# A three-bank ring for scores and transposes, with the split of the maxima and the normalising of outputs on GpSimd

### What does this kernel compute?

```python
xn = layernorm(x)                      # x: 8 x 512 x 256
q  = xn @ Wq.T + bq + 4 * (xn @ Aq.T @ Bq.T)     # v alike, k without the extra term
weights = softmax(q @ k.T / 4)         # 16 heads of 16, 512 x 512 for each
attn = (weights @ v) @ Wo.T + bo
moe  = sum over the best 2 of 8 experts of w_e * down_e(silu(gate_e(xn)) * up_e(xn))
out  = x + attn + moe
```

### What was edited?

- The bank `misc` becomes a third bank of `st_ps`. `score_t`, MT, OT, NT and WO take the three banks in turn in the order of their issue; before each, TensorE waits for the entry that held the bank before.
- The maxima are split into a high and a low part on GpSimd (`split_max`), both parts are transposed at once, and ScalarE copies the result out of the bank. Before, VectorE split them after the transpose.
- OT is copied out by ScalarE; VectorE takes the reciprocals from that copy (`denominators`), and GpSimd multiplies (`divide_out`). Before, VectorE did both from the bank.
- WO goes in two uses of 512 columns instead of four of 256. NT moves to unit 1.

```diff
 PLAN = {
-    (0, 1): ["MT"], (0, 3): ["OT"], (0, 5): ["NT0"], (0, 7): ["NT1"],
-    (1, 1): ["MT"], (1, 3): ["OT"], (1, 4): ["WO0"], (1, 5): ["WO1"], (1, 6): ["WO2"], (1, 7): ["WO3"],
-    (2, 1): ["MT"], (2, 3): ["OT"],
-    (3, 1): ["MT"], (3, 3): ["OT"],
+    (0, 1): ["MT"], (0, 2): ["OT"],
+    (1, 0): ["NT0"], (1, 1): ["NT1", "MT"], (1, 2): ["OT"], (1, 4): ["WO0"], (1, 6): ["WO1"],
+    (2, 1): ["MT"], (2, 2): ["OT"],
+    (3, 1): ["MT"], (3, 2): ["OT"],
 }
...
+RING_BANK = {entry: n % RING for n, entry in enumerate(ring_order("mid"))}
...
             def use(b, kind, g, name):
...
                 if name == "MT":
-                    u1, par = (0, 0) if kind == "start" else (G * b + g + 1, (g + 1) % 2)
-                    pe.wait_ge(max_done, NP * (u1 + 1))
-                    last = pe.transpose(bank[0:NS, 0:P], nmax[:, par, :, :].rearrange("p r k -> p (r k)"), ident)
+                    u1 = 0 if kind == "start" else G * b + g + 1
+                    pe.wait_ge(mt_split, u1 + 1)
+                    pe.transpose(bank[0:2 * NS, 0:P], nmax_split[:, :, :].rearrange("p l k -> p (l k)").bitcast(F32), ident)\
+                      .then_inc(mt_full, 1)
...
-            def score_t(u, g, n):
+            def score_t(b, kind, g, n):
...
-                wait_if(pe, exp_done, NS * u + (n - 1))
-                pe.matmul(st_ps[:, r, :], stack[rows, g, 1, T * j + P * t:T * j + P * t + P],
+                ring_turn(b, kind, (g, n))
+                pe.matmul(st_ps[:, RING_BANK[(g, n)], :], stack[rows, g, 1, T * j + P * t:T * j + P * t + P],
...
+            def split_max(u, par):
+
+                pool.wait_ge(max_done, NP * u + NP)
+                wait_if(pool, mt_full, u)
+                settle(pool)
+                src = nmax[:, par, :, :].rearrange("p r k -> p (r k)")
+                pool.tensor_copy(nmax_split[:, 0, :], src).then_inc(mt_chain, 1)
+                pool.wait_ge(mt_chain, u + 1)
+                pool.tensor_tensor(nmax_split[:, 1, :], src, nmax_split[:, 0, :].bitcast(F32), ALU.subtract).then_inc(mt_split, 1)
+
+            def divide_out(w, gw):
+
+                pool.wait_ge(rden_done, w + 1)
+                settle(pool)
+                o4 = ot_sb[:, :].rearrange("p (t h n) -> p t h n", t=TT, h=HG)
+                dst = on[:, :, D * HG * gw:D * HG * gw + D * HG].rearrange("p t (h d) -> p t h d", h=HG)
+                pool.tensor_tensor(dst, o4[:, :, :, 0:D], rden[:, :, :, :].to_broadcast([P, TT, HG, D]), ALU.mult).then_inc(ot_free, 1)
...
             def attention(b, kind):
+                u = G * b
+                if kind != "first":
+                    split_max(u + 1, 1)
+                    divide_out(u - 1, G - 1)
                 place_v(b, G - 1)
                 gather(b)
+                split_max(u + 2, 0)
+                divide_out(u, 0)
                 if kind != "last":
                     place_v(b + 1, 0)
+                split_max(u + 3, 1)
+                divide_out(u + 1, 1)
+                if kind != "last":
                     place_v(b + 1, 1)
                 combine(b)
                 if kind != "last":
+                    split_max(u + 4, 0)
+                divide_out(u + 2, 2)
+                if kind != "last":
                     place_v(b + 1, 2)
```

More of the change, by code:

```diff
@@ L52 @@
 PLAN = {
-    (0, 1): ["MT"], (0, 3): ["OT"], (0, 5): ["NT0"], (0, 7): ["NT1"],
-    (1, 1): ["MT"], (1, 3): ["OT"], (1, 4): ["WO0"], (1, 5): ["WO1"], (1, 6): ["WO2"], (1, 7): ["WO3"],
-    (2, 1): ["MT"], (2, 3): ["OT"],
-    (3, 1): ["MT"], (3, 3): ["OT"],
-}
-EPI = ["OT", "NT0", "NT1", "WO0", "WO1", "WO2", "WO3"]
-LAST_BATCH = {"NT0", "NT1", "WO0", "WO1", "WO2", "WO3"}
+    (0, 1): ["MT"], (0, 2): ["OT"],
+    (1, 0): ["NT0"], (1, 1): ["NT1", "MT"], (1, 2): ["OT"], (1, 4): ["WO0"], (1, 6): ["WO1"],
+    (2, 1): ["MT"], (2, 2): ["OT"],
+    (3, 1): ["MT"], (3, 2): ["OT"],
+}
+EPI = ["OT", "NT0", "NT1", "WO0", "WO1"]
+LAST_BATCH = {"NT0", "NT1", "WO0", "WO1"}
+RING = 3
 def uses(kind, g, i):
@@ L73, in uses, with ring_order, ring_before @@
     return out
[L76 to L86, removed]
-    if kind == "first":
[L88 to L94, removed]
+def ring_order(kind):
+    out = []
+    for g in range(G):
+        for i in range(STEPS):
+            out += [(g, 2 * i), (g, 2 * i + 1)] + [(g, name) for name in uses(kind, g, i)]
+    return out
+RING_BANK = {entry: n % RING for n, entry in enumerate(ring_order("mid"))}
+if len(RING_BANK) % RING == 1:
+    RING_BANK[ring_order("mid")[-1]] = 1
+def ring_before(kind, entry):
+    here = ring_order(kind)
+    for other in reversed(here[:here.index(entry)]):
+        if RING_BANK[other] == RING_BANK[entry]:
+            return other, 0
+    if kind == "first":
+        return None, 0
+    for other in reversed(ring_order("mid")):
+        if RING_BANK[other] == RING_BANK[entry]:
+            return other, 1
 def lora_attention_moe(nc, x, wqT, wkT, wvT, woT, bq, bk, bv, bo, aq, bqT, av, bvT, rw, rb, wg, wu, wd, cst, out):
@@ L193, in lora_attention_moe @@
         nmax = sb("nmax", [P, 2, 2, NP])
-        nmax_hi = sb("nmax_hi", [NS, P], F32R)
-        nmax_lo = sb("nmax_lo", [NS, P], F32R)
+        nmax_split = sb("nmax_split", [P, 2, 2 * NP], F32R)
+        nmax_rows = sb("nmax_rows", [2 * NS, P], F32R)
+        ot_sb = sb("ot_sb", [P, T])
+        rden = sb("rden", [P, TT, HG, 1])
         o_sb = work[:, 0:T]
@@ L201, in lora_attention_moe @@
         yb = work[:, 5 * T + TT * C:5 * T + 3 * TT * C].rearrange("p (k c) -> p k c", k=2 * TT)
-        rden = sb("rden", [P, TT, HG, 1])
         pos_g = sb("pos_g", [P, 2 * TT], I32)
@@ L220, in lora_attention_moe, with bank_of @@
         s_ps = ctx.enter_context(nc.psum_tensor("s_ps", [P, 4, T], F32))
-        st_ps = ctx.enter_context(nc.psum_tensor("st_ps", [P, 2, T], F32))
+        st_ps = ctx.enter_context(nc.psum_tensor("st_ps", [P, RING, T], F32))
         o_ps = ctx.enter_context(nc.psum_tensor("o_ps", [P, T], F32))
-        misc = ctx.enter_context(nc.psum_tensor("misc", [P, T], F32))
-        p_ps, a_xt_ps, v_ps = s_ps[:, 0:2, :], s_ps[:, 2:4, :], st_ps
+        misc = st_ps[:, 2, :]
+        p_ps, a_xt_ps, v_ps = s_ps[:, 0:2, :], s_ps[:, 2:4, :], st_ps[:, 0:2, :]
         rt_ps, rk_ps = o_ps, misc
         prep_ps = [misc, o_ps, p_ps[:, 0, :], p_ps[:, 1, :]]
[L229 to L236, removed]
+        gu_ps, dn_ps, xt_ps, ht_ps = s_ps[:, 0:2, :], s_ps[:, 2:4, :], st_ps[:, 0:2, :], [o_ps, misc]
+        epi_banks = {"OT": misc, "NT0": s_ps[:, 0, :], "NT1": s_ps[:, 1, :], "WO0": s_ps[:, 2, :], "WO1": s_ps[:, 3, :]}
+        def bank_of(kind, g, name):
+            if kind == "start":
+                return misc
+            return epi_banks[name] if kind == "epi" else st_ps[:, RING_BANK[(g, name)], :]
         w_in, staged_in, whi_done, wlo_done = sems("w_in", "staged_in", "whi_done", "wlo_done")
@@ L256, in lora_attention_moe @@
         ht_full, hT_done, dn_full, y_done = sems("ht_full", "hT_done", "dn_full", "y_done")
-        misc_full, misc_free = sems("misc_full", "misc_free")
+        mt_full, ot_full, nt_full, wo_full = sems("mt_full", "ot_full", "nt_full", "wo_full")
+        mt_free, ot_free, nt_free, wo_free = sems("mt_free", "ot_free", "nt_free", "wo_free")
         stack_in = [sem(f"stack_in{g}") for g in range(G)]
@@ L261, in lora_attention_moe @@
         av_done, vst_in, vaug_done, osb_ready = sems("av_done", "vst_in", "vaug_done", "osb_ready")
-        mt_chain, ot_chain = sems("mt_chain", "ot_chain")
+        mt_chain, mt_split, ot_copied, rden_done = sems("mt_chain", "mt_split", "ot_copied", "rden_done")
         posg_done, wg_done, yb_in, comb_chain, comb_done = sems("posg_done", "wg_done", "yb_in", "comb_chain", "comb_done")
@@ L369, in load_stack, with load_max @@
                         sp.dma_start(dst, src).then_inc(stack_in[g], 16)
-            def load_max(b, g, freed):
-                sp.wait_ge(misc_free, freed)
+            def load_max(b, g):
+                sp.wait_ge(mt_free, G * b + g + 1)
                 for r in range(2):
-                    for row, src in ((64 * r + SROWS, nmax_hi), (64 * r + SROWS + 1, nmax_lo)):
+                    for part in range(2):
+                        row, at = 64 * r + SROWS + part, NS * part + NP * r
                         sp.dma_start(stack[row:row + 1, g, 0, :].bitcast(F32).rearrange("p (k q) -> p k q", k=NP),
-                                     src[NP * r:NP * r + NP, :].bitcast(F32)).then_inc(max_in[g], 16)
+                                     nmax_rows[at:at + NP, :].bitcast(F32)).then_inc(max_in[g], 16)
             load_x(0, 0)
@@ L458, in expert_step @@
                 if c == -2:
-                    load_max(0, 0, 1)
+                    load_max(0, 0)
                 if c >= 1:
@@ L479, in load_res, with store_out @@
                 sp.dma_start(res, rows_of(x, d)).then_inc(res_in, 16)
-            def store_out(d, freed):
-                sp.wait_ge(misc_free, freed)
```

(106 more changed lines are left out.)

### What does the profiler show before the change?

The page is one execution under the profiler, slowest core; times in us unless marked ns, Lnnn a source line. Parts: engine busy times, 40 slices in busy tenths (PEclk is TensorE's granted clock), DMA queues, the critical chain, the costliest instruction groups (busy, mean ns, idle before and its releaser), DMA issues.

```text
span 881.9 us, 18655 instructions
## 1 busy us (share of the span) xinstructions
PE 785.2 (89%) x5074; PEld 444.6 (50%) x5075; DVE 604.8 (69%) x1257; ACT 424.1 (48%) x865; POOL 256.4 (29%) x311
## 2 busy tenths in 40 slices
PE   3867677674799999996799999999999999999997
PEld 2644444451688888885333443433434334343343
DVE  5655545447477777774688888788887878878841
ACT  0222222220233333332257767677676776767764
POOL 4354444333000000000035305308053170531713
PEclk9988888886799999999569999999999999999999
DMA  5377777676333333336353524445335453454310
GB/s 185 110 229 215 222 219 202 199 204 207 94 102 101 103 101 105 101 101 138 90 104 81 144 63 98 117 111 129 76 97 119 110 134 70 97 122 106 85 50 24
DMA packets 86200, 109.43 MB, mean 124 GB/s; under 512 B 12276, under 2 KB 61462, under 8 KB 86166
## 3 DMA queue, kind: packets, MB, share of 16 engines
q1 hardware_dynamic: 79446, 91.71, 38.1%
q0 software_dynamic: 6144, 16.79, 7.7%
q10 hardware_dynamic: 576, 0.52, 0.2%
HBM read 63.36 MB, written 45.09 MB: 123 GB/s over the span
## 4 chain that ended last, share of the span: by engine, by line
PE 71%; DMA 15%; DVE 5%; SPq 5%; ACT 2%; issue 2%; POOL 0%; ACTq 0%; POOLq 0%; DVEq 0%
PE st_ps L717 18%; PE s_ps L673 17%; PE o_ps L729 16%; DMA qk_scr<-qk_lo 14%; PE s_ps L629 7%; PE misc L620 3%; PE misc L612 2%; PE st_ps L657 2%; SPq L354 2%; SPq L369 2%; DVE qk_lo L916 1%; ACT qk_hi L799 1%; DVE work L910 1%; PE misc L616 1%; PE o_ps L688 1%
## 5 line engine op out<-in xcount | busy, mean ns | idle before, releaser
L1089 DVE TENSOR_REDUCE nmax<-s_ps 128x2 f32<-128x1024 f32 x256 | 311.5, 1223 | 64.3 <-PE s_ps L629 63.7
L868 ACT ACTIVATE probs<-st_ps 128x512 f32<-128x512 f32 x512 | 278.0, 595 | 137.1 <-PE st_ps L717 124.6
L717 PE MATMUL st_ps<-stack 50*128 50x512 f32 x512 | 182.7, 509 | 1.6 <-DMA stack<-nmax_lo 0.8
L729 PE MATMUL o_ps<-probs,v_aug 128*32 128x256 f32 x2048 | 167.8, 400 | 0.4
L629 PE MATMUL s_ps<-stack 48*128 48x512 f32 x512 | 137.4, 447 | 8.6 <-issue 5.4
L717 PEld LDWEIGHTS st_ps<-stack 50*128 50x128 f32 x512 | 69.3, 188 | 120.6 <-ACT probs L868 93.0
L1186 POOL COPY v_aug<-v_st 128x256 f32<-128x256 f32 x32 | 12.6, 400 | 344.4 <-DMA v_st<-v_scr 211.0
L673 PE MATMUL s_ps<-wgu_hi,qk_hi 128*128 x288 | 104.2, 402 | 0.7 <-DVE qk_hi L1099 0.7
L729 PEld LDWEIGHTS o_ps<-probs,v_aug 128*32 128x32 f32 x2048 | 41.0, 109 | 94.0 <-issue 64.5
L827 ACT ACTIVATE work<-s_ps 128x256 f32<-128x256 f32 x72 | 27.6, 384 | 118.7 <-PE s_ps L673 118.7
L1163 POOL DMA_INDIRECT xg_scr<-work,pos_b x64 | 66.0, 1032 | 64.0 <-DVE pos_b L959 45.9
(11 more groups left out here) (150 smaller groups left out, 1030.6 us busy)
## 6 DMA issues: line engine op xcount, KB each, us to landing
stack<-qk_scr SPq DMA_DIRECT2D x128, 128.0 KB, 3.0
work<-xg_scr SPq DMA_DIRECT2D x72, 128.0 KB, 2.1
yg_scr<-work SPq DMA_DIRECT2D x72, 128.0 KB, 1.7
work<-in_x SPq DMA_DIRECT2D x16, 512.0 KB, 4.1
qk_scr<-qk_hi SPq DMA_DIRECT2D x32, 256.0 KB
qk_scr<-qk_lo SPq DMA_DIRECT2D x32, 256.0 KB
stack<-qk_scr SPq DMA_DIRECT2D x128, 64.0 KB, 3.1
v_scr<-work SPq DMA_DIRECT2D x8, 512.0 KB
```

What stands on the lines that cost most here:

```text
L717: pe.matmul(st_ps[:, r, :], stack[rows, g, 1, T * j + P * t:T * j + P * t + P], stack[rows, g, 0, T * j:T * j + T], start=True, stop=True) ...
L729: last = pe.matmul(o_ps[32 * j:32 * j + 32, n:n + T // 2], v_aug[:, g, t, j, :], probs[:, t % 2, T * j + n:T * j + n + T // 2], start=(t = ...
L868: act.activation(probs[:, t % 2, T * j:T * j + T], st_ps[:, n % 2, :], ACT.Exp, scale=float(D) ** -0.5).then_inc(exp_done, 1)
L1089: dve.tensor_reduce(nmax[:, g % 2, :, k], s_ps[:, h:h + 2, :], X, ALU.max, negate=True).then_inc(max_done, 1)
```

### What were the times without the change?

| what | value |
|---|---|
| median of 3 runs (lowest, highest) | 888.29 us (887.39, 895.51) |
| the profiled execution: time, span | 884.07 us, 881.9 us |
| busy: PE, DVE, ACT, POOL | 785.2, 604.8, 424.1, 256.4 us |
| 600 to 800 us: one row maximum on DVE (L1089) | 1223 ns, 8 to a unit |
| 600 to 800 us: one exponential on ACT (L868) | 595 ns, 16 to a unit |
| 600 to 800 us: busy PE, DVE, ACT, POOL | 200.0, 161.7, 137.4, 74.7 us |

### What happened to the run time?

The kernel now needs 22.7% more time.

The changed kernel took 1093.2 us (median of 4 runs, 1086.99 to 1111.29) against 887.84 us (886.05 to 895.51): 1.2269 times as long, 95% interval [1.2178, 1.2361], 205 us more. Executions of one kernel differ by a few per cent, the longest with a lower mean granted clock (the changed kernel's 1111.29 us at 0.769, the other three at 0.785 to 0.804), so that medians are of all of them and ratios with their intervals of the faster ones alone.

A forecast was written before the change was run, and what follows sets the result against it. The prediction took TensorE to set the pace in attention. A middle batch became 55.0 - 5.5 + 16.5 + 5 = 71 us, 16 more; six make 96, so 888 + 96 + 4 = 988 us, range 955 to 1020.

The forecast's parts named there:

- Waits in units 3 and 1: Middle of attention: TensorE waits for GpSimd's split behind combine, 16.5 us in six batches, and behind the gather, 5 us in seven.
- The split itself: GpSimd's split of the maxima, ahead of TensorE's transpose MT: about 0.8 us.
- What the third bank saves: TensorE's pairs of transposed scores: most of 0.51 us saved every second step, 1.4 us a unit, about 5.5 us a batch.
- Slow restart after the waits: TensorE may restart slowly after the long stalls: a few us, 4 us added for the whole kernel.
- First and last batch: The first and last batches of attention gain about what they lose, so nothing was added for them.
- The way to the other side: GpSimd reaches its splits before MT is due, 32 units each save 1.4 us: about 845 us; faster by over 1%: 0.05.

### Why was the prediction right in direction and too low?

**The main cause.** TensorE's transpose of the maxima was made to wait for a split of half a microsecond that stands in GpSimd's list behind long work. In the middle batches TensorE stood for 17.2 us in the last of a batch's four units (unit 3), until the four sums of `combine`, which add residual and expert rows, were over, and for up to 6.0 us in the second (unit 1), until the eight transfers of the gather of expert rows were issued; with the first and last batch 153.8 us in all. After such a wait it worked at half clock, which cost another 14 us or so in each middle batch. With the split alone moved to GpSimd in the kernel before, the time was 1025 us; with nothing changed but the order of GpSimd's list, so that the two splits stand ahead of gather and combine, the changed kernel fell from 1093 to 961 us; with idle matmuls in the waits, so that the clock held, it took 1035 us.

**Waits in units 3 and 1: right.** I had worked out 16.5 and 5 us from the order of the lists and from the times of combine and gather before. The rows gave 17.1 to 17.5 us in unit 3 of all six middle batches and 5.95 or 5.96 in unit 1 of four of them. In the other two the half clock lasted through unit 0 and into unit 1, and the wait in unit 1 was 0.81 us or none, since the gather was then over in time. The split itself, taken at 0.8 us, took half a microsecond.

**What the third bank saves: about right.** I had counted 5.5 us a batch, from pairs of scores that took 0.94 us instead of 0.43. With the waits filled by idle matmuls, so that the clock held, a batch had 50.4 us of work instead of 55.0: 4.6 us saved. That is the saving of the whole change, since the third bank was not run alone; but the mechanism shows in the pairs, which in that kernel's chain of waits took 0.43 to 0.62 us from 680 to 719 us, none of them 0.94.

**Slow restart after the waits: this term failed.** I had added "a few us", 4 for the whole kernel. It cost about 14 us in every middle batch. A changed batch took 85.7 us: 21.2 standing, 50.4 of work at full clock, and the rest, 14.1, for the clock. About the same comes out of the steps: 37.4 us a batch were worked at half clock, where a step takes 2.16 us instead of 1.24, so that 0.92 / 2.16 = 43% of them are lost, 16 us. Six middle batches make 85 to 96 us of it, most of the 105 us by which the forecast was too low. With the waits filled whole by idle matmuls (17 and 5 us) the granted clock stayed at 1.00, and a batch fell from 85.7 to 73.8 us although TensorE did more.

The profile before could have told. In it TensorE was never idle in the middle batches and its clock stood at 1.00; but where attention starts, after slices with idle time, the page shows 0.5 and 0.6 for two slices of 22 us each, and in the trace the clock stood at 0.50 for 41 us (415 to 456 us). I read that as a few us.

The Trainium skill, "TensorE: Matmul & The Clock Gate", section "Part 1: The HAM clock gate (the "warmup" mystery)", says that the low clock is the default and that activity releases it. The traces agree as to the two levels (0.50 and 1.00) and to the fall after idleness (0.50 from 742 to 748 us, where TensorE stood). That activity releases the low clock they show only in part: from 574.75 to 624.90 us TensorE was busy for 50.10 of 50.15 us and the clock stayed at 0.50.

**First and last batch: wrong.** I let their gains and losses cancel. Of the 205 us, six times 85.7 - 55.0 = 30.7 make 184; 21 are left for these two. In the first batch alone TensorE waited 11.88 and 7.95 us for splits.

**The way to the other side** (GpSimd reaches its splits before they are due; 845 us) did not come about. With the split on VectorE and the division ahead of combine the kernel still took 904 us, by what remained of waits and half clock and by a longer end (the last 18.5 us instead of 10.3), though a batch in which the clock held took 52.1 us.

### What carries over to other kernels?

Before handing a short step of a critical chain to an engine with idle time, read that engine's list in order: the step costs what stands ahead of it there, and the share of busy time (29% for GpSimd here) says nothing of it. Where TensorE has run without a pause, price a new wait as the wait plus the work at half clock behind it; here that second part was some 2 to 16 us a batch (an estimate: 43% of the time at half clock), with waits from 1.4 to 17 us. Idle matmuls held the clock where they covered the whole wait, and did not where they left 5.16 us of it open.

### What did the runs show of the hardware that I had not expected?

- How long the clock stays down does not follow from the length of the wait. In the six middle batches of the changed kernel, standing for 17.1 to 17.5 us was followed by 10, 24, 24, 24, 50 and 50 us of work at half clock; in the kernel with the split on VectorE, standing for 2.34 us by 10 to 27 us; TensorE was busy nearly all of that time. In the kernel with the split on VectorE and the division ahead of combine, each of six batches had the same two pauses of 1.4 and 0.35 us: the clock stayed at 1.00 in two of them, fell to 0.50 for 3.4 us in two, and for 17.1 and 20.5 us in the others. What decides it the runs do not show. Two of these batches, as windows:

```profile
662.00:666.00 4.00, 2.23 (x21) 1.00 0.83 142
666.00:670.00 4.00, 4.00 (x40) 1.00 0.02 4
...
818.00:822.00 4.00, 2.75 (x32) 1.00 0.76 163
822.00:826.00 4.00, 3.45 (x21) 0.78 0.29 41
826.00:830.00 4.00, 4.00 (x26) 0.50 0.01 1
```

- A cast of 16 columns on VectorE, from SBUF to SBUF, took 2.83 us instead of 0.17 while GpSimd worked on a sum of 3.60 us, and ended with that sum; so it went in each of the middle batches. In the kernel before, the corresponding cast read PSUM, in 0.27 us. The Trainium skill, "SBUF — State Buffer", section "🔬 SBUF: two separate sides", says that the two engines share a pair of ports under a lock, taken by a GpSimd instruction or by a VectorE one in a two-port mode or with two inputs in SBUF, that the first to start holds it for the whole instruction, and that the other blocks fully. The 2.83 us agree with that, as the sum began 0.80 us before the cast; whether the cast ran in such a mode no run shows. By the rows, moving this step off GpSimd's list did not take it out of GpSimd's way.
